# Placing of rope, maxima and stack products, the first maxima store, and 64-row score tiles in an eight-core attention and expert kernel

## The chip, the cores and the metric

The kernel runs on the 8 NeuronCores of one Trainium2 chip, one program for all. Cores 0 to 3 take the first sequence of the batch, cores 4 to 7 the second; each core computes a quarter of a sequence's query rows and all keys and values itself, so the cores exchange nothing. The time is that of the slowest core, in microseconds (us), from the start of an execution to its end. Below, TensorE or PE is the matrix engine, VectorE or DVE the vector engine, ScalarE or ACT the activation engine, POOL is GpSimd, SP is the engine that issues DMAs here.

## What is computed

Three residual steps on x of shape (2, 2048, 256), float32: half an expert layer, causal attention with 16 heads of width 16, half an expert layer again.

```python
def _L0_attn_ref(x, wq, bq, wqc, bqc, wqr, bqr, wkv, bkv, wkr, bkr, wkc, bkc, wv, bv, wo, bo):
    cq = _gelu(x @ wq + bq)
    q_c = cq @ wqc + bqc
    q_r = x @ wqr + bqr
    ckv = _gelu(x @ wkv + bkv)
    k_r = x @ wkr + bkr
    k_c = ckv @ wkc + bkc
    v = (ckv @ wv + bv).reshape(b, s, H, HD).transpose(0, 2, 1, 3)
    q_r = _apply_rope(q_r, cos, sin)
    k_r = _apply_rope(k_r, cos, sin)
    q = _gelu(jnp.concatenate([q_c, q_r], axis=-1)).reshape(b, s, H, HD).transpose(0, 2, 1, 3)
    k = _gelu(jnp.concatenate([k_c, k_r], axis=-1)).reshape(b, s, H, HD).transpose(0, 2, 1, 3)
    scores = jnp.einsum('bhqd,bhkd->bhqk', q, k) * scale
    scores = jnp.where(causal[None, None], -jnp.inf, scores)
    attn = jax.nn.softmax(scores, axis=-1)
    out = jnp.einsum('bhqk,bhkd->bhqd', attn, v)
    return out.transpose(0, 2, 1, 3).reshape(b, s, E) @ wo + bo

def _L0_ffn_ref(x, Wr, br, We, be):
    logits = jnp.einsum('btc,ec->bte', x, Wr) + br
    gates = jax.nn.softmax(logits, axis=-1)
    mask = (gates > 0.5).astype(x.dtype)
    h = jnp.einsum('btc,edc->bted', x, We) + be
    return jnp.einsum('bted,bte->btd', h, mask)

x = x + 0.5 * _L0_ffn_ref(_layernorm(x), ...)
x = x + _L0_attn_ref(_layernorm(x), ...)
x = x + 0.5 * _L0_ffn_ref(_layernorm(x), ...)
```

## The kernel before

Every engine has its queue written out by hand, and each wait is a semaphore count; no scheduler reorders. The stages are the router and the first expert layer (to about 78 us of the span), four blocks of 512 rows, a drain, the attention of four head groups, and the second expert layer.

**Blocks.** For each block n (loop over `NBLK`) TensorE forms the compressed rows (L1083, the block's first product, bank 6), transposes the next block (L1039), and then the plain keys (L1091), values (L1095), plain queries of the core's own rows (L1103) and the rotary parts: keys (L1113) into bank 7 and, into the same bank, own queries (L1121). ScalarE applies gelu and copies. VectorE adds the value bias, writes the query tile `qs0` (L1459) and multiplies the rotary parts by cosine and sine (L1474, L1478), first for the 512 keys, then for the 128 own queries; this is called rope below. The own-query rotation must wait until the key part has been read out of bank 7. POOL adds the two products (L730).

**Split values.** Keys and queries are used as a rounded part (float32r) and a remainder. POOL forms remainders (L735, L741), and "stack" products (L1061, L1062) with 0/1 matrices `selects` put rounded part, rounded part again and remainder onto rows 0 to 47 of each half of the partitions, one half for each of two heads. ScalarE copies the stacked keys to `ks0` (plain heads, in the block) or `ks1` (rotary heads, in the drain), and the stacked rotary queries to `qs1`. Rows 48 and 49 of a half carry the negated row maximum.

**Maxima.** Softmax needs each query row's maximum first. A maxima product (L1051, `ks,qs`) makes 128 x 512 scores in a bank, VectorE reduces it (L1437, or L1440 with the causal mask). `attention_steps` lists them: those of head group 0 stand in the blocks (`EARLY`, three places a block) and in the drain, with the stack products of the rotary keys; those of groups 1 to 3 between the scores of the group before, placed by a planner that keeps a clock for TensorE, VectorE and ScalarE. `m_fold` negates and splits a group's maxima, `m_turn` transposes them (L1165), VectorE copies them (`mrow`, L1498), and SP stores them into rows 48 and 49 (L627). Only then may a group's scores begin.

**Attention.** For each key tile and each pair of heads TensorE makes two score products (L1178), one for each head x, over all 128 partitions: the queries of the other half are zero. Two mask products (L1181) follow, ScalarE takes the exponential (L878), and four value products (L1194), one for each head, write four 32-row strips of bank 6. In the last head group each unit is one key tile; tile steps of the second expert layer (transpositions, projection, router) are put between them.

SP's queue, after the loads for the blocks, holds the loads of the output weights `wo`, `bo` and of the residual rows `x_own` (L615 to L618), behind waits for the stacked queries among others, and then the four maxima stores.

## Time and profile before

| | |
|---|---|
| median of 3 runs | 344.06 us (343.01 to 344.53) |
| profiled execution | 343.07 us |
| its span, slowest core (core 1) | 341.6 us (all cores 337.0 to 341.6) |
| busy share of the span: PE, DVE, ACT, POOL | 79%, 58%, 41%, 16% |
| chain of work that ended last, by engine | PE 69%, DVE 13%, DMA 6%, issue 4%, POOL 3%, ACT 3% |

A row of a timeline gives start, duration, engine, line of the kernel, operation, what it writes and reads, sizes and count, and in brackets the idle time of the engine before it with what ended it. A duration of matmuls includes the modelled end of the last one, so the distance of two starts tells more of the pace. The chain of waits follows the last instruction back to what released it; there a duration is the stretch until the next piece.

### The profile page before, as it was taken

To read this page: it belongs to the slowest core of one execution; us is meant where nothing else is said; L and a number is where in the kernel's file an instruction comes from. 1 tells how busy PE (TensorE), PEld (TensorE's weight loads), DVE (VectorE), ACT (ScalarE), POOL (GpSimd) and SP (SyncE) were. 2 spreads that over 40 slices of the span, in tenths; PEclk is the share of its full clock that TensorE was granted. 3 is DMA by queue.
4 is the path that set the end of the run, shared out by engine and by line. 5 is a ranking of instruction groups with operands and counts; after the bars stand their busy time and mean duration, and the time that the engine had idled before them with its cause. 6 is when DMAs were issued, how large, how long until landed. Compare 5 with 4: busy or idle time off the path is not lost.

```text
span 341.6 us, 4673 instructions; the slowest of 8 cores (337.0 to 341.6 us)
## 1 busy us (share of the span) xinstructions
PE 270.1 (79%) x1671; PEld 173.7 (51%) x1671; DVE 199.1 (58%) x506; ACT 140.6 (41%) x207; POOL 54.7 (16%) x88
## 2 busy tenths in 40 slices
PE   0296159408896969599739999999999899988995
PEld 0232137204563636366426765666567445765673
DVE  1742855600657576867818888888888001227775
ACT  0156200004663634347516455454644577632100
POOL 9710040410132323261000030000000000001000
PEclk9999558955998989969959999999999989989999
DMA  5998640143020100000040000000000000000000
GB/s 157 248 286 198 156 115 0 36 125 124 0 61 3 61 0 0 0 0 2 1 108 3 0 2 3 2 0 5 2 0 2 4 0 2 1 2 1 15 17 31
DMA packets 13211, 15.14 MB, mean 44 GB/s; under 512 B 1926, under 2 KB 10638, under 8 KB 13168
## 3 DMA queue, kind: packets, MB, share of 16 engines
q1 hardware_dynamic: 12800, 14.00, 15.3%
q0 software_dynamic: 384, 0.80, 0.8%
q8 instruction: 15, 0.25, 0.3%
q14 instruction: 12, 0.10, 0.1%
HBM read 11.70 MB, written 3.80 MB: 45 GB/s over the span
## 4 chain that ended last, share of the span: by engine, by line
PE 69%; DVE 13%; DMA 6%; issue 4%; POOL 3%; ACT 3%; SPq 1%; DVEq 0%; POOLq 0%
PE psum L1051 12%; PE psum L1178 11%; PE psum L1194 9%; PE psum L1262 7%; PE psum L974 4%; PE psum L1083 3%; PE psum L959 3%; DMA qs<-mrow 3%; DVE by_sin L1478 2%; DVE qs L1459 2%; PE psum L1095 2%; DMA xs<-xn_d 2%; PE psum L1062 2%; PE psum L1061 2%; PE psum L1181 2%
## 5 line engine op out<-in xcount | busy, mean ns | idle before, releaser
L878 ACT ACTIVATE prob<-psum 128x1024 f32<-128x1024 f32 (+15 forms) x86 | 69.4, 846 | 57.6 <-PE psum L1181 57.4
L1437 DVE TENSOR_REDUCE pmax<-psum 128x1 f32<-128x512 f32 x96 | 61.8, 684 | 21.5 <-PE psum L1051 20.8
L1051 PE MATMUL psum<-ks,qs 128*128 128x512 f32 x160 | 65.5, 471 | 3.3 <-DVE by_sin L1478 0.8
L1178 PE MATMUL psum<-qs,ks 128*128 128x32 f32 (+15 forms) x256 | 53.8, 323 | 8.0 <-DMA qs<-mrow 7.9
L1178 PEld LDWEIGHTS psum<-qs,ks 128*128 128x128 f32 x256 | 44.4, 193 | 19.3 <-DMA qs<-mrow 9.2
L1440 DVE CUSTOM_DVE_ANT_0 unread_max<-psum,mask_q 128x512 f32<-128x512 f32 x64 | 42.5, 687 | 10.8 <-PE psum L1051 10.5
L1194 PE MATMUL psum<-prob,vg 128*17 128x512 f32 (+15 forms) x512 | 38.0, 401 | 0.0
L1051 PEld LDWEIGHTS psum<-ks,qs 128*128 128x128 f32 x160 | 28.1, 195 | 17.6 <-issue 7.8
L1262 PE MATMUL psum<-wet_r,ks 128*128 128x512 f32 x96 | 26.4, 422 | 0.0
L1262 PEld LDWEIGHTS psum<-wet_r,ks 128*128 128x128 f32 x96 | 18.0, 196 | 4.7 <-issue 0.9
L1181 PE MATMUL psum<-mask_right,mask_left 128*128 128x32 bf16 (+1 forms) x172 | 19.5, 192 | 0.0
L1194 PEld LDWEIGHTS psum<-prob,vg 128*17 128x17 f32 x512 | 10.7, 97 | 17.1 <-issue 9.9
L1450 DVE TENSOR_TENSOR vg<-psum,bv_s 128x256 f32<-128x256 f32 x16 | 6.1, 420 | 22.1 <-PE psum L1095 22.1
L940 PE MATMUL psum<-ident,xs 128*128 128x128 f32 x32 | 6.2, 357 | 14.9 <-DVE xs L1280 14.9
L764 POOL TENSOR_TENSOR mhl<-nmax,mhl 128x16 f32<-128x16 f32 x4 | 0.9, 222 | 106.5 <-DVE mhl L1492 106.5
L1039 PE MATMUL psum<-ident,xs 128*128 128x128 f32 x32 | 5.4, 326 | 13.2 <-DMA xs<-xn_d 13.2
L940 PEld LDWEIGHTS psum<-ident,xs 128*128 128x128 f32 x32 | 5.0, 186 | 17.0 <-issue 14.1
L1181 PEld LDWEIGHTS psum<-mask_right,mask_left 128*128 128x128 bf16 x172 | 10.2, 101 | 6.0 <-issue 4.8
L1039 PEld LDWEIGHTS psum<-ident,xs 128*128 128x128 f32 x32 | 4.8, 174 | 15.8 <-issue 15.8
L974 PE MATMUL psum<-wet_r,xh_a 128*128 128x512 f32 x32 | 12.3, 471 | 0.2 <-DVE xl_a L1346 0.2
L845 ACT ACTIVATE ks<-psum,cols_s 128x1024 fp32r<-128x1024 f32 x8 | 8.6, 1111 | 5.4 <-PE psum L1062 5.3
L730 POOL TENSOR_TENSOR gel_r<-by_cos,by_sin 128x640 f32<-128x640 f32 x4 | 6.2, 1539 | 25.7 <-DVE by_sin L1478 25.7
(198 smaller groups left out, 394.2 us busy)
## 6 DMA issues: line engine op xcount, KB each, us to landing
xs<-x_dram SPq DMA_DIRECT2D x4, 512.0 KB, 8.6
wet_s<-wet_dram SPq DMA_DIRECT2D x4, 512.0 KB, 13.4
xn_d<-xs SPq DMA_DIRECT2D x4, 512.0 KB, 9.7
xs<-xn_d SPq DMA_DIRECT2D x4, 512.0 KB, 7.2
cos_s<-cos_t_dram SPq DMA_DIRECT2D x4, 256.0 KB, 3.2
sin_s<-sin_t_dram SPq DMA_DIRECT2D x4, 256.0 KB, 3.8
x_d<-x_dram SPq DMA_DIRECT2D x1, 512.0 KB, 12.7
x_own<-x_d SPq DMA_DIRECT2D x4, 128.0 KB, 4.1
```

What stands on the lines that cost most here:

```text
L878: act.activation(prob[:, prob_slot(g, i), 2 * p:2 * p + 2, 0:unit.width], psum[:, 2 * p:2 * p + 2, 0:unit.width], ACT.Exp, scale=SCALE).th ...
L940: last = pe.transpose(psum[:, 2 * (n % 2) + k, t * P:(t + 1) * P], xn_of(TPB * n + t)[:, k * P:(k + 1) * P], ident[:, :])
L959: last = pe.matmul(psum[0:NE, 4 + n % 2, :], wrt_s[:, k, :], xnT_of(n)[:, k, :], start=(k == 0), stop=(k == KT - 1))
L974: last = pe.matmul(psum[:, q % RING, :], x_of(u, x, k), wet_r[:, w, k, c * BLK:(c + 1) * BLK], start=(n == 0), stop=(n == 3 * KT - 1))
L1051: pe.matmul(psum[:, slot.bank, :], qpair(g, h // 2)[:, h % 2, a * P:(a + 1) * P], kpair(g, h // 2)[:, c * BLK:(c + 1) * BLK], start=True, ...
L1083: last = pe.matmul(psum[:, 6, :], wcq_s[:, k, :], rows[:, k, :], start=(k == 0), stop=(k == KT - 1))
L1178: pe.matmul(psum[:, 2 * p + x, at:at + Q - OWN * j], kpair(g, p)[:, j * P:(j + 1) * P], qpair(g, p)[:, x, OWN * j:Q], start=(at == 0), sto ...
L1181: last = pe.matmul(first_columns(psum[:, 2 * p + x, :], unit), mask_left[:, :], mask_right[:, :].unsqueeze(1).to_broadcast([P, len(unit.ti ...
L1194: last = pe.matmul(psum[h * VW:h * VW + VC, 6, OWN * j:Q], vg[:, j, g * HG + h, :], prob[:, prob_slot(g, i), h, at:at + Q - OWN * j], star ...
L1262: last = pe.matmul(psum[:, q % RING_OWN, :], (xh_e, xl_e)[x][:, k, a * P:(a + 1) * P], wet_r[:, w, k, c * BLK:(c + 1) * BLK], start=(n == ...
L1437: dve.reduce_max(best, psum[:, slot.bank, :], AX_X).then_inc(c_read, 1)
L1440: dve.tensor_tensor_reduce(out=unread_max[:, slot.n % 2, :], in0=psum[:, slot.bank, :], in1=mask_q[:, :], scale=1.0, scalar=LOWEST, op0=AL ...
```

## The change

Five edits:

1. The own-query rotation of block n stands behind the first product of block n+1 (`turned_queries`), and VectorE's own-query part of rope stands at the start of block n+1. The last block's stands right after the loop.
2. VectorE no longer writes `qs0`. ScalarE copies the rounded queries straight into it, a half at a time, and POOL then subtracts on the 16 remainder rows of each half (`low_queries`). The sign columns are gone, and the signs in `SELECTS` with them.
3. Maxima are placed by a table (`PLACED`): in block 3, 5 + 2 + 2 instead of 6 + 3 + 3, none between the key rotation and the stack products. The three left over open the drain. The drain goes by half stacks with two maxima behind each, and the stacked queries come in two halves around the transposition of the maxima.
4. SP issues the first maxima store before it waits for the loads of `wo`, `bo` and `x_own`.
5. In head group 3 the score products read only rows 0 to 49 or 64 to 113, and the mask products rows 0 to 32 or 64 to 96, so that the two heads lie on different 64-row tiles of the array. The mask constants are filled in both halves.

At the end of a block on TensorE, before; names are those of the program, `part0` the split plain keys, `wr2_s` the rotary weights, `wcq_s` the weights of the first product:

```order
L1113 MATMUL psum<-xnT4,wr2_s 128x512 [waits b_by]
L1113 MATMUL psum<-xnT4,wr2_s 128x512
L1051 MATMUL psum<-ks0,qs0 128x512 [waits c_read,b_query,b_stacked] x2
L1061 MATMUL psum<-part0,selects 128x512 [waits c_read,b_low_k]
L1062 MATMUL psum<-part0,selects 128x512
L1121 MATMUL psum<-xnT4,wr2_s 128x128 [waits b_by]
L1121 MATMUL psum<-xnT4,wr2_s 128x128
L1083 MATMUL psum<-xnT_other,wcq_s 128x512 [waits b_gel_q,b_xnT]
```

The same place now (between the first and the last stack products stand six more, as before):

```order
L1075 MATMUL psum<-ks0,qs0 128x512 [waits c_read,b_query,b_stacked] x2
L1149 MATMUL psum<-xnT4,wr2_s 128x512 [waits b_by]
L1149 MATMUL psum<-xnT4,wr2_s 128x512
L1085 MATMUL psum<-part0,selects 128x512 [waits c_read,b_low_k]
L1086 MATMUL psum<-part0,selects 128x512
L1115 MATMUL psum<-xnT_other,wcq_s 128x512 [waits b_gel_q,b_xnT]
L1115 MATMUL psum<-xnT_other,wcq_s 128x512
L1101 MATMUL psum<-xnT4,wr2_s 128x128 [waits b_by]
```

The rotation with its wait for rope (`b_by`) moved behind the next block's first product, and the two maxima from behind the key rotation to ahead of it.

The end of the drain on TensorE, before (`mhl` are the split maxima, `part_q` the split rotary queries):

```order
L1051 MATMUL psum<-ks0,qs0 128x512 [waits c_read] x4
L1061 MATMUL psum<-part_q,selects 128x512 [waits b_stacked,b_low_r]
L1062 MATMUL psum<-part_q,selects 128x512
L1165 MATMUL psum<-ident,mhl 8x128 [waits c_read,c_lo]
L1051 MATMUL psum<-ks0,qs0 128x512 [waits c_read] x8
L1178 MATMUL psum<-qs0,ks0 128x512 [waits s_vpad,b_stacked,c_mst0]
```

And now:

```order
L1085 MATMUL psum<-part_q,selects 128x512 [waits b_stacked,b_low_r]
L1086 MATMUL psum<-part_q,selects 128x512
L1075 MATMUL psum<-ks0,qs0 128x512 [waits c_read] x3
L1194 MATMUL psum<-ident,mhl 8x128 [waits c_read,c_lo]
L1085 MATMUL psum<-part_q,selects 128x512 [waits b_stacked,b_low_r]
L1075 MATMUL psum<-ks0,qs0 128x512 [waits c_read] x8
L1208 MATMUL psum<-qs0,ks0 128x512 [waits s_vpad,b_stacked,c_mst0]
```

Half of the query stacks went ahead of the maxima that follow the fold, half behind the transposition, and one maximum fewer stands there. SP's queue, now:

```order
L614 DMA qs<-mrow 2x2x512 [waits c_read]
L614 DMA qs<-mrow 2x2x512
L551 TENSOR_LOAD count_i [waits s_mask_b,ff_moved,b_stacked,p_count,b_query,b_v]
L629 DMA wo_s<-wo_dram 128x2x256
L630 DMA bo_s<-bo_dram 128x256
L632 DMA x_own<-x_d 32x4x256 x4
```

Before, both rows of this store stood behind the `x_own` loads. The core of the diff:

```diff
+ROW_GROUPS = (G - 1,)
...
-SELECTS = ((0, 0, 1.0), (0, 2, -1.0), (1, 1, 1.0), (2, 0, 1.0), (2, 1, 1.0), (3, 2, -1.0))
+PLACED = ((0, 0, 0), (2, 2, 4), (4, 6, 8), (5, 7, 9))
...
-    for n in range(NBLK):
-        order += [("stack", n)] + last[4 + 3 * n:7 + 3 * n]
-    order += [("m_fold", 0)]
...
+    for n in range(2 * NBLK):
+        order += [("stack", n)] + last[start + 2 * n:start + 2 * n + 2]
+    order += [("m_fold", 0), ("stack_q", 0)]
...
-    for _ in range(4):
+    for _ in range(3):
         take()
-    order += [("stack_q",), ("m_turn", 0)]
+    order += [("m_turn", 0), ("stack_q", 1)]
...
+            for e in STEPS:
+                if e[0] == "m_turn" and not e[1]:
+                    store_maxima(*e[1:])
+
+
             sp.wait_ge(bs["v"], TPB * NBLK)
...
             for e in STEPS:
-                if e[0] == "m_turn":
...
+                if e[0] == "m_turn" and e[1]:
+                    store_maxima(*e[1:])
...
+            def low_queries(n):
+
+                for x in range(2):
+                    rows = slice(HALF * x + 2 * HD, HALF * x + 3 * HD)
+                    query = qs0[rows, :, x, n * OWN_BLK:(n + 1) * OWN_BLK]
+                    pool.wait_ge(bs["high_q"], 2 * n + x + 1)
...
+                    pool.tensor_tensor(query, gel_q[rows, :, :], query.bitcast(F32), ALU.subtract).then_inc(bs["query"], 1)
...
                 low_plain(n)
+                low_queries(n)
                 if n:
                     low_roped(n - 1)
...
-                act.copy(high_q[:, :, :], gel_q[:, :, :]).then_inc(bs["high_q"], 1)
+                for x in range(2):
+                    half = slice(HALF * x, HALF * (x + 1))
+                    act.copy(qs0[half, :, x, n * OWN_BLK:(n + 1) * OWN_BLK], gel_q[half, :, :]).then_inc(bs["high_q"], 1)
...
+            def turned_queries(n):
+
+                pe.wait_ge(bs["by"], BY * n + BY // 2)
+                for k in range(KT):
+                    last = pe.matmul(own_view(psum[:, ROT_BANK, 0:OWN_BLK]), wr2_s[:, k, 0, :],
+                                     own_columns((xnT4, xnT_other)[n % 2][:, k, :]), start=(k == 0), stop=(k == KT - 1))
+                last.then_inc(bs["rot_mm"], 1)
...
                 last.then_inc(bs["cc_mm"], 1)
+                if n:
+                    turned_queries(n - 1)
                 if n + 1 < NBLK:
                     turn_block(n + 1)
...
+            turned_queries(NBLK - 1)
...
-                            pe.matmul(psum[:, 2 * p + x, at:at + Q - OWN * j], kpair(g, p)[:, j * P:(j + 1) * P],
-                                      qpair(g, p)[:, x, OWN * j:Q], start=(at == 0), stop=False, skip_group_check=True)
+                            rows = slice(HALF * x, HALF * x + ROWS_M) if g in ROW_GROUPS else slice(0, P)
+                            pe.matmul(psum[:, 2 * p + x, at:at + Q - OWN * j], kpair(g, p)[rows, j * P:(j + 1) * P],
+                                      qpair(g, p)[rows, x, OWN * j:Q], start=(at == 0), stop=False, skip_group_check=True)
...
+                        rows = slice(HALF * x, HALF * x + OWN + 1) if g in ROW_GROUPS else slice(0, P)
...
             for n in range(NBLK):
                 first, second, third, _ = EARLY[n]
+                if n:
+                    rope(n - 1, 1)
...
-                dve.wait_ge(bs["high_q"], n + 1)
-                for x in range(2):
-                    half = slice(HALF * x, HALF * (x + 1))
-                    dve.scalar_tensor_tensor(out=qs0[half, :, x, n * OWN_BLK:(n + 1) * OWN_BLK], in0=gel_q[half, :, :],
...
+                rope(n, 0)
+            rope(NBLK - 1, 1)
+            dve.wait_ge(bs["gel_q"], G * NBLK)
+            dve.memset(psum[:, 6, :], 0.0).then_inc(s_vpad, 1)
...
-    return mask_q, np.concatenate([left, 0 * left]), np.concatenate([right, 0 * right])
+    return mask_q, np.concatenate([left, left]), np.concatenate([right, right])
```

## Rows read from the trace of the kernel before

**Rows 1.** Timeline of TensorE, 76 to 180 us: the own-query rotations.

```profile
93.60 0.71 PE L1121 MATMUL psum<-xnT,wr_s 128*128 128x128 f32 x4 [1.35 <-DVE by_sin L1478]
...
108.46 1.22 PE L1121 MATMUL psum<-xnT_other,wr_s 128*128 128x128 f32 x4 [3.39 <-DVE by_sin L1478]
...
125.52 1.22 PE L1121 MATMUL psum<-xnT,wr_s 128*128 128x128 f32 x4 [3.22 <-DVE by_sin L1478]
...
144.19 0.71 PE L1121 MATMUL psum<-xnT_other,wr_s 128*128 128x128 f32 x4 [3.64 <-DVE by_sin L1478]
```

**Rows 2.** Chain of waits: first product of block 1 and of block 2.

```profile
94.31 1.72 PE psum L1083 x4
...
109.68 2.60 PE psum L1083 x4
```

**Rows 3.** Windows, block 3: length; busy us of PE, PEld, DVE, ACT, POOL; clock.

```profile
126.73:144.19 17.46, 13.52 (x47) 7.67 (x46) 14.08 (x29) 7.44 (x13) 4.52 (x4) 0.95 0.00 0
```

**Rows 4.** Timeline of VectorE, 76 to 180 us: query products and rope.

```profile
103.86 2.20 DVE L1459 SCALAR_TENSOR_TENSOR qs<-gel_q,cols_s,high_q 64x512 fp32r<-64x512 f32 x2
106.09 0.75 DVE L1474 SCALAR_TENSOR_TENSOR by_cos<-psum,br_s,cos_s 128x512 f32<-128x512 f32 x1
106.87 1.53 DVE L1478 SCALAR_TENSOR_TENSOR by_sin<-psum,br_s,sin_s 64x512 f32<-64x512 f32 x2
...
145.32 0.73 DVE L1478 SCALAR_TENSOR_TENSOR by_sin<-psum,br_s,sin_s 64x128 f32<-64x128 f32 x2
```

**Rows 5.** Groups by line, POOL, 76 to 180 us (busy, mean ns).

```profile
L730 POOL TENSOR_TENSOR gel_r<-by_cos,by_sin 128x640 f32<-128x640 f32 x4 | 6.2, 1539 | 25.7 <-DVE by_sin L1478 25.7
...
L735 POOL TENSOR_TENSOR part<-gel_k,part 128x512 fp32r<-128x512 f32 x4 | 5.1, 1268 | 28.1 <-ACT part L860 28.1
```

**Rows 6.** Timelines of TensorE, ScalarE, VectorE, 76 to 180 us: drain.

```profile
153.16 0.39 PE L1061 MATMUL psum<-ks,selects 128*128 128x512 f32 x1
153.39 0.40 PE L1062 MATMUL psum<-ks,selects 128*128 128x512 f32 x1
...
149.44 1.12 ACT L887 ACTIVATE ks<-psum,cols_s 128x1024 fp32r<-128x1024 f32 x1
...
146.09 2.48 DVE L1437 TENSOR_REDUCE pmax<-psum 128x1 f32<-128x512 f32 x4
```

**Rows 7.** Timelines of VectorE, SP, TensorE, 76 to 180 us: first store.

```profile
165.69 0.68 DVE L1498 CAST mrow<-psum 8x512 fp32r<-8x512 f32 x1 [1.06 <-PE psum L1165]
...
170.58 1.84 SPq L618 DMA_DIRECT2D x_own<-x_d  x4
172.46 1.48 SPq L627 DMA_DIRECT2D qs<-mrow  x2
...
176.41 1.22 PE L1178 MATMUL psum<-qs,ks 128*128 128x512 f32 x2 [6.17 <-DMA qs<-mrow]
```

**Rows 8.** Timelines of TensorE, VectorE, 258 to 300 us: into head group 3.

```profile
267.08 0.48 PE L1178 MATMUL psum<-qs,ks 128*128 128x256 f32 x2
267.41 0.21 PE L1181 MATMUL psum<-mask_right,mask_left 128*128 128x32 bf16 x2
267.55 1.06 PE L1194 MATMUL psum<-prob,vg 128*17 128x320 f32 x16
...
270.62 0.73 PE L1178 MATMUL psum<-qs,ks 128*128 128x512 f32 x2 [1.52 <-DMA qs<-mrow]
...
267.36 0.68 DVE L1498 CAST mrow<-psum 8x512 fp32r<-8x512 f32 x1 [2.86 <-PE psum L1165]
```

**Rows 9.** Timeline of TensorE, 258 to 300 us: inside head group 3.

```profile
281.54 0.95 PE L1194 MATMUL psum<-prob,vg 128*17 128x448 f32 x8
282.42 0.62 PE L1178 MATMUL psum<-qs,ks 128*128 128x384 f32 x2
282.88 0.21 PE L1181 MATMUL psum<-mask_right,mask_left 128*128 128x32 bf16 x2
282.94 0.57 PE L1178 MATMUL psum<-qs,ks 128*128 128x352 f32 x2
```

More of the change, by code:

```diff
@@ L1099, in _ @@
                 values_of(1)
+                for e in second:
+                    maxima(e)
                 pe.wait_ge(bs["gel_k"], n + 1)
@@ L1107, in _ @@
                 values_of(3)
-                for e in second:
+                for e in third:
                     maxima(e)
@@ L1114, in _ @@
                 last.then_inc(bs["rot_mm"], 1)
-                for e in third:
-                    maxima(e)
                 stack_plain(stack)
-                pe.wait_ge(bs["by"], BY * n + BY // 2)
-                for k in range(KT):
-                    last = pe.matmul(own_view(psum[:, ROT_BANK, 0:OWN_BLK]), wr2_s[:, k, 0, :], own_columns(rows[:, k, :]),
-                                     start=(k == 0), stop=(k == KT - 1))
-                last.then_inc(bs["rot_mm"], 1)
+            turned_queries(NBLK - 1)
             readers = {"t_turn": (d_att, 1), "t_heads": (d_attT, 1), "t_proj": (d_x2, 1), "t_rows": (fe["high"], 1),
@@ L1444, in _, with values_of @@
+            def values_of(n, half):
+                for t in range(2 * half, 2 * half + 2):
+                    dve.wait_ge(bs["v_mm"], TPB * n + 2 * half + 2)
+                    dve.tensor_tensor(vg[:, TPB * n + t, :, 0:HD],
+                                      psum[:, half, (t % 2) * E:(t % 2 + 1) * E].rearrange("p (h w) -> p h w", h=H),
+                                      bv_s[:, :].rearrange("p (h w) -> p h w", h=H), ALU.add).then_inc(bs["v"], 1)
             for n in range(NBLK):
```

126 lines of the change are left out of this document (63 added, 63 removed).

## The prediction

> **What bounds the kernel now.** I read the page's chain of waits first: TensorE holds 69% of it, VectorE 13%, DMA 6%, so the question is where the tensor queue stands still. The timeline of each engine from 76 to 180 us answers it. Each of the four blocks ends with TensorE waiting for VectorE's rope before it may run the own-query rotation: 1.35, 3.39, 3.22 and 3.64 us [rows 1]. Behind two of the three long waits the products that follow run slowly, as at the lower of the clock's levels (1.2 and 2.4 GHz): the rotation takes 1.22 instead of 0.71 us [rows 1] and the next block's first product 2.60 instead of 1.72 [rows 2]; the granted clock is 0.95 of full on the mean of block 3 [rows 3]. No engine fills a block: in the last one VectorE has 14.08 of 17.46 us, ScalarE 7.44, POOL 4.52 [rows 3]. It is a ring of waits.
>
> Next comes the drain, from the last rope product (145.32 + 0.73 = 146.05) [rows 4] to the copy of the first maxima (165.69 + 0.68 = 166.37) [rows 7]: 20.3 us. Then nothing but a store: scores start at 176.41, and TensorE idled 6.17 us for it [rows 7]. From there on the tensor queue is nearly full until the scores end.
>
> **Blocks.** The own-query rotation of block n moves behind the first product of block n+1. Rope's first part (0.75 + 1.53 = 2.3 us [rows 4]) starts when the key rotation ends; TensorE then still has eight stack products, 8 x 0.23 = 1.86 us at the spacing of [rows 6], and 1.72 us of the next block's first product [rows 2]: 3.6 us of cover for 2.3. It holds only if VectorE is free by then: the two query products ahead of rope (2.20 us in [rows 4], where POOL ran beside them) leave VectorE, and the maxima are placed ahead of the key rotation. So three waits go, and the last becomes about 0.45, as no next block hides it (2.3 - 1.86). Gains: 1.35 + 3.39 + 3.22 + 3.64 - 0.45 = 11.15. With no idle stretch the clock should stay up: two first products 0.88 us less each, two rotations 0.51 less each: 2.8. Three maxima leave the last block, 3 x 0.23 = 0.7. Sum **-14.6**.
>
> What is late next? The work taken off VectorE lands on ScalarE (two half-height copies for one cast, about 0.6 us more a block, in a block of 12 to 13 of which it fills 7.44 [rows 3]) and on POOL: two subtractions on 16 rows, 512 elements long. No row shows 16 rows on POOL. A subtraction of 128 x 512, 1.27 us [rows 5], is the nearest; the bounds are 0.5 and twice that, 2.5. I take 1.27, as the length along the free axis is the same. POOL's block is then 4.5 [rows 3] + 2 x 1.27 = 7.1 us. The subtraction of the roped parts waits behind the new ones, and ScalarE's copies ahead of both; in the last block POOL is done about 1 us before the next sum needs it. POOL can slow VectorE where both read SBUF: of the two products in [rows 4] the 2.20 us are against about 1.53 for two of that shape. For four blocks with more POOL work I add **+1.0** (0 to 2).
>
> **Drain.** Now 16 + 3 maxima and eight half stacks. Its start is serial: sum on POOL, gelu and casts on ScalarE, first stack copy, which began at 149.44 and took 1.12 [rows 6], so 3.4 + 1.1 = 4.5 us after the last rope product; TensorE needs that copy before its third half stack. From there a half is four products (0.93 us) and two maxima (0.48), 1.41 us, over the 1.24 that VectorE needs for two (2.48 for four [rows 6]) and the 1.12 of ScalarE. Six more: 8.5. Then on VectorE two maxima, the fold (counted as one) and three maxima at 0.62 and the copy at 0.68: 4.4. Sum 17.4 against 20.3, **-2.9** (0 to -5). Before, stack products and maxima came in longer runs, and each engine waited in turn.
>
> **Store.** SP's queue now holds the first store ahead of the loads of the output weights and residual rows, which occupied SP until 170.58 + 1.84 = 172.4 [rows 7]. The loads now stand behind the store's wait; nobody needs them until the fold of head group 1, over 20 us later. The price of a bare store comes from the last head group: copy done at 267.36 + 0.68 = 268.04, scores at 270.62, 2.6 us [rows 8]. What is late next is TensorE's own eight maxima ahead of the scores: VectorE must have read five, 5 x 0.62, plus one product, 3.3 us. The exponential's table load lies beside them. From copy to scores was 10.0, becomes 3.3: **-6.7** (-5.5 to -7.4).
>
> **Head groups 0 to 2.** One maximum more lies in them (+0.23), and the transposition of the last maxima now stands behind a group of 256-wide scores: 267.55 - 267.08 = 0.47 [rows 8]. TensorE idles there already (1.52), so it counts in full: **+0.7** (-1.0 to +1.5: in the old trace the scores at 176.41 began slowly, 1.22 against 0.73 us [rows 7, 8]; now VectorE begins 1.5 us behind instead).
>
> **Last head group.** Its 64 score products, 272 columns wide on average, cost 0.45 ns a column by the stack products (0.23 us for 512 [rows 6]): 7.8 us of a tensor queue that is full here. On two row tiles the pair writes two banks and could run side by side; no row of this trace shows row tiles. The nearest rows show four column tiles: eight products of 448 columns start at 281.54 and the next group at 282.42, 0.88 us [rows 9], where one after another they would take 8 x 0.43 x 448/512 = 3.0 us (0.43 is a quarter of 1.72 [rows 2]): 3.4 of 4. So two tiles give 1.7, saving 41%: 3.2; the bounds are 0 and half, 3.9. The masks save 0.4 (0 to 0.9, at 0.06 us a pair [rows 9]). Against it stands a change of tiling: masks followed by column-tiled products space them 0.14 us (267.41 to 267.55 [rows 8]), by scores of their own kind 0.06 [rows 9], so a change costs 0.08. I count 16 added changes, where transpositions and projections of the finished tiles stand beside scores: +1.3 (0 to 3). Net **-2.3** (-4.8 to +3). The feed-forward part behind it moves along.
>
> The Trainium skill (TensorEngine Tiling (Array Packing), Tiling Modes) says that a change of tiling mode drains the array, which speaks against mixing 64-row scores with 128-row products. The 0.14 against 0.06 us agrees that it costs something. The same page (Theoretical Speedup) gives up to twofold for a contraction of at most 64; by it alone the group would gain 3.9 and not 3.2 us. No run shown yet has row tiles.
>
> **Sum.** -14.6 + 1.0 - 2.9 - 6.7 + 0.7 - 2.3 = -24.8. The profiled execution took 343.07 (span 341.6): 318.3. It lies 1.0 under the median of 344.06; in that measure about **319**.
>
> **Rivals.**
> (1) The row tiles do not pair, or the changes of tiling eat the gain: the group costs 1.3 instead of -2.3, 3.6 more: 323. For it: products on other tilings stand between at 16 places. Against: column tiles do overlap.
> (2) The clock falls in the drain. If the short waits at its start are enough, products take 1.22/0.71 = 1.7 times as long [rows 1]: 0.7 x 8 x 1.41 = 7.9 more, 327. For it: TensorE waits about 1 us there twice. Against: the 1.35 us wait left the rotation at 0.71.
> (3) POOL's subtractions take 2.5 us: 2 x 1.25 less the slack of 1.0 in the last block, and as much again where the drain waits for the last roped parts: 321 to 323.
> (4) Slower than before: POOL takes over each block. Its block is 4.5 + 2t; from t = 4.2 it exceeds the 12.9 us that the last block is left with (17.46 less 3.64, 0.88 and 0.7, plus 0.7 for the rotation moved in), and each further us costs 8 over four blocks. The gain is gone and 1.7 more lost at t = 7.5, six times the 1.27: 346. For it: 16 rows of a strided tile have no row here. Against: POOL's sums and subtractions go with their length, 640 elements in 1.54 and 512 in 1.27 [rows 5].
> (5) The blocks stay in step with rope (VectorE late with maxima, so that rope ends after the next first product): half of the 11.15 stays, 325.
>
> **Chances.** Forecast 0.62, (1) 0.16, (2) 0.07, (3) 0.07, (4) 0.03, (5) 0.05. The low end takes the tiles at their best (-2.5), no POOL contention (-1.0) and a fast start of the scores (-1.0): 314. The high end takes in (1), (3), (5) and most of (2): 327. A measurement of this kernel tells 0.5%, 1.7 us, from no change. Faster by more than that: all but (4) and a remnant, 0.94; within 0.02; slower 0.04.
>
> **What would show it.** Right: the four rotations start without a wait but the last; first products of 1.72 us; last rope product near 131; copy of the first maxima near 149; scores of head group 0 at 152, right behind their eight maxima; pairs in the last head group starting together. Wrong: a POOL subtraction on 16 rows well over 1.3 us, stack products spaced 0.43 in the drain, or score pairs one after another.

## The result, and the profile after

Median of 4 runs 315.71 us (315.01 to 316.96), the kernel before beside it 343.53 (342.59 to 344.53): a ratio of 0.919, 95% interval 0.915 to 0.924. The profiled execution took 315.09 us; its span is 313.6 us on the slowest core (core 4), 306.9 to 313.6 over all.

The stages below run from one row to the next: the first product of block 0, the end of the last rope product, the end of the copy of the first maxima, the first scores, the first scores of head group 3, the first chunk of the last expert layer, the end. "Predicted" is the prediction's term (blocks: -14.6 + 1.0).

| us | start | blocks | drain | store | groups 0 to 2 | group 3 | tail |
|---|---|---|---|---|---|---|---|
| before, core 1 | 79.7 | 66.3 | 20.3 | 10.0 | 94.2 | 31.8 | 39.2 |
| changed, core 4 | 78.8 | 51.0 | 17.2 | 3.6 | 93.4 | 31.8 | 37.8 |
| difference | -0.9 | -15.3 | -3.1 | -6.4 | -0.8 | 0.0 | -1.4 |
| predicted | 0 | -13.6 | -2.9 | -6.7 | +0.7 | -2.3 | 0 |
| all cores, before | | 66.3 to 68.1 | 19.1 to 20.4 | 9.6 to 11.3 | 94.2 to 95.2 | 30.6 to 31.8 | 37.8 to 39.2 |
| all cores, changed | | 50.2 to 51.3 | 17.2 | 3.6 to 3.7 | 93.3 to 93.4 | 28.3 to 31.9 | 37.8 |

The sum, 28.0 us, came out 3.2 better than the 24.8 forecast, and one term is missing on the core that sets the time: head group 3. Of the 3.2, start and tail give 2.3. The forecast left both at 0. The start differs by 3 to 4 us from core to core in either kernel, and the tail by 1.4 before the change and in most other runs below, so this part is luck. The page's chain of waits, by engine, has shifted towards TensorE (69% and VectorE 13% before):

```profile
PE 74%; DVE 10%; DMA 6%; POOL 4%; issue 4%; ACT 2%; SPq 0%; POOLq 0%; DVEq 0%
```

First the parts that came as forecast. "Warm" below means at the upper clock level, 2.4 GHz.

TensorE at the end of blocks 2 and 3, changed kernel, core 4 (columns as in [rows 1]):

```profile
114.48 1.88 PE L1115 MATMUL psum<-xnT_other,wcq_s 128*128 128x512 f32 x4
116.19 0.61 PE L1101 MATMUL psum<-xnT,wr_s 128*128 128x128 f32 x4
...
118.83 0.47 PE L1075 MATMUL psum<-ks,qs 128*128 128x512 f32 x1 [1.09 <-DVE pmax L1468]
...
127.92 0.71 PE L1101 MATMUL psum<-xnT_other,wr_s 128*128 128x128 f32 x4 [0.44 <-DVE by_sin L1487]
```

The first product starts at 114.48 and the rotation 1.71 us behind it with no idle time, where [rows 1] show 3.22. The last rotation waits 0.44, as worked out (0.45). One new wait of 1.09 us appeared: the fifth maxima of block 3 now stand where VectorE is still in rope's second part.

VectorE and POOL, same core, block 3:

```profile
125.56 0.75 DVE L1483 SCALAR_TENSOR_TENSOR by_cos<-psum,br_s,cos_s 128x512 f32<-128x512 f32 x1 [0.33 <-PE psum L1149]
126.34 1.53 DVE L1487 SCALAR_TENSOR_TENSOR by_sin<-psum,br_s,sin_s 64x512 f32<-64x512 f32 x2
...
124.29 2.70 POOL L756 TENSOR_TENSOR qs<-gel_q,qs 16x512 fp32r<-16x512 f32 x2 [1.40 <-ACT qs L892]
```

VectorE now waits for the key rotation (0.33 us), not the other way round. Two 16-row subtractions take 2.70 us, 1.28 each on the mean of all eight: 16 rows cost what 128 do. Rope's products kept the 0.75 and 1.53 of [rows 4] while POOL worked beside them.

Drain and store, same core: TensorE, then VectorE, then SP:

```profile
134.12 0.50 PE L1085 MATMUL psum<-ks,selects 128*128 128x512 f32 x1 [0.40 <-ACT ks L911]
145.29 0.60 PE L1194 MATMUL psum<-ident,mhl 128*8 128x128 f32 x4 [0.86 <-DVE pmax L1471]
147.84 2.92 PE L1075 MATMUL psum<-ks,qs 128*128 128x512 f32 x5 [0.33 <-DVE pmax L1471]
150.59 0.63 PE L1208 MATMUL psum<-qs,ks 128*128 128x512 f32 x2
...
146.28 0.68 DVE L1534 CAST mrow<-psum 8x512 fp32r<-8x512 f32 x1
...
146.98 1.48 SPq L614 DMA_DIRECT2D qs<-mrow  x2
149.70 0.38 SPq L629 DMA_DIRECT2D wo_s<-wo_dram  x1
```

These answer to [rows 6, 7]. The only idle times that the timeline marks in the drain for a copy or a maximum are 0.40 and 0.86 us. The store goes at 146.98, the loads behind it, and the scores start at 150.59 with no wait for the store. They are warm: 0.63 us for what took 1.22 at 176.41 in [rows 7].

Head group 3 on the slowest core, 4, TensorE:

```profile
243.99 0.80 PE L1208 MATMUL psum<-qs,ks 50*128 50x512 f32 x2 [1.82 <-DMA qs<-mrow]
244.59 0.25 PE L1212 MATMUL psum<-mask_right,mask_left 33*128 33x32 bf16 x2
244.77 1.91 PE L1225 MATMUL psum<-prob,vg 128*17 128x288 f32 x16
...
257.49 0.43 PE L1208 MATMUL psum<-qs,ks 50*128 50x352 f32 x2
257.76 0.19 PE L1212 MATMUL psum<-mask_right,mask_left 33*128 33x32 bf16 x2
```

The same place on core 1:

```profile
243.76 0.50 PE L1208 MATMUL psum<-qs,ks 50*128 50x512 f32 x2 [1.81 <-DMA qs<-mrow]
244.09 0.20 PE L1212 MATMUL psum<-mask_right,mask_left 33*128 33x32 bf16 x2
244.22 1.06 PE L1225 MATMUL psum<-prob,vg 128*17 128x288 f32 x16
```

And TensorE's busy time and granted clock (the column behind the bracket) in stretches of both cores:

```profile
core 1: us, PE busy (x), PEclk, DMA share, GB/s
...
244.00:248.00 4.00, 3.44 (x42) 1.00 0.02 4
...
core 4: us, PE busy (x), PEclk, DMA share, GB/s
...
244.00:248.00 4.00, 4.00 (x28) 0.50 0.02 4
248.00:252.00 4.00, 4.00 (x28) 0.50 0.00 0
252.00:256.00 4.00, 4.00 (x30) 0.73 0.00 0
```

Both cores idle 1.8 us for the last maxima store. Core 1 goes on at 2.4 GHz: 0.33 us from a score pair to its mask, 28.4 us for the group. Core 4 goes on at 1.2 GHz for some 10 us (two stretches at 0.50 and half of the third): 0.60 for the same pair, 1.91 us for value products that take 1.06, 31.8 us for the group. Cores 1, 3, 5 and 7 stayed up, 0, 2, 4 and 6 fell. Once warm, core 4's pair of 352 columns also starts its mask 0.27 us later (257.49 to 257.76).

### The profile page after: what moved, and what is told of

It is laid out like the page before. It is cut to its first block, busy times and chain, and to the rows that moved or that the text cites. A ratio compares the mean times of both kernels' runs of the same rounds, so it can differ in the third digit from the quotient of the medians.

```text
span 313.6 us, 4694 instructions; the slowest of 8 cores (306.9 to 313.6 us)
## 1 busy us (share of the span) xinstructions
PE 258.8 (83%) x1671; PEld 166.2 (53%) x1671; DVE 192.3 (61%) x498; ACT 143.2 (46%) x213; POOL 64.4 (21%) x96
## 4 chain that ended last, share of the span: by engine, by line
PE 74%; DVE 10%; DMA 6%; POOL 4%; issue 4%; ACT 2%; SPq 0%; POOLq 0%; DVEq 0%
PE psum L1075 12%; PE psum L1208 12%; PE psum L1225 11%; PE psum L1293 7%; PE psum L998 4%; PE psum L1115 3%; PE psum L983 3%; PE psum L1129 2%; PE psum L1149 2%; PE psum L1085 2%; PE psum L1086 2%; DMA qs<-mrow 2%; DMA xs<-xn_d 2%; PE psum L1063 2%; PE psum L1212 1%
## 5 line engine op out<-in xcount | busy, mean ns | idle before, releaser
L903 ACT ACTIVATE prob<-psum 128x1024 f32<-128x1024 f32 (+15 forms) x86 | 69.0, 845 | 51.4 <-PE psum L1212 51.3
L1075 PE MATMUL psum<-ks,qs 128*128 128x512 f32 x160 | 61.9, 448 | 2.8 <-DVE pmax L1468 1.1
L1208 PE MATMUL psum<-qs,ks 128*128 128x32 f32 (+28 forms) x256 | 49.0, 337 | 2.1 <-DMA qs<-mrow 2.0
L1208 PEld LDWEIGHTS psum<-qs,ks 128*128 128x128 f32 (+1 forms) x256 | 40.7, 195 | 14.8 <-ACT prob L903 6.2
L1225 PE MATMUL psum<-prob,vg 128*17 128x512 f32 (+15 forms) x512 | 39.6, 415 | 0.0
L1075 PEld LDWEIGHTS psum<-ks,qs 128*128 128x128 f32 x160 | 27.1, 189 | 14.4 <-issue 7.1
L1293 PE MATMUL psum<-wet_r,ks 128*128 128x512 f32 x96 | 25.2, 407 | 0.0
L1225 PEld LDWEIGHTS psum<-prob,vg 128*17 128x17 f32 x512 | 10.8, 98 | 17.6 <-issue 10.6
L1212 PE MATMUL psum<-mask_right,mask_left 128*128 128x64 bf16 (+2 forms) x172 | 18.8, 197 | 0.0
L1212 PEld LDWEIGHTS psum<-mask_right,mask_left 128*128 128x128 bf16 (+1 forms) x172 | 9.6, 100 | 4.8 <-issue 3.4
L684 POOL TENSOR_TENSOR rstd<-mean_var,eps_s 128x4 f32<-128x4 f32 (+1 forms) x8 | 1.8, 227 | 48.5 <-DVE mean_var L1564 45.4
L756 POOL TENSOR_TENSOR qs<-gel_q,qs 16x512 fp32r<-16x512 f32 x8 | 10.2, 1281 | 5.9 <-ACT qs L892 5.3
```

Of the source, the lines that this page charges most:

```text
L756: pool.tensor_tensor(query, gel_q[rows, :, :], query.bitcast(F32), ALU.subtract).then_inc(bs["query"], 1)
L903: act.activation(prob[:, prob_slot(g, i), 2 * p:2 * p + 2, 0:unit.width], psum[:, 2 * p:2 * p + 2, 0:unit.width], ACT.Exp, scale=SCALE).th ...
L1075: pe.matmul(psum[:, slot.bank, :], qpair(g, h // 2)[:, h % 2, a * P:(a + 1) * P], kpair(g, h // 2)[:, c * BLK:(c + 1) * BLK], start=True, ...
L1208: pe.matmul(psum[:, 2 * p + x, at:at + Q - OWN * j], kpair(g, p)[rows, j * P:(j + 1) * P], qpair(g, p)[rows, x, OWN * j:Q], start=(at == 0 ...
L1212: last = pe.matmul(first_columns(psum[:, 2 * p + x, :], unit), mask_left[rows, :], mask_right[rows, :].unsqueeze(1).to_broadcast([rows.sto ...
L1225: last = pe.matmul(psum[h * VW:h * VW + VC, 6, OWN * j:Q], vg[:, j, g * HG + h, :], prob[:, prob_slot(g, i), h, at:at + Q - OWN * j], star ...
```

## Experiments

**Theory.** The three placement edits gain where they stand, in the blocks by freeing VectorE ahead of rope. Row tiles save 2.3 us of head group 3, but only at the full clock, and the wait ahead of the group lets the clock fall. **Rivals:** changes of tiling eat the row tiles' gain; the rotation's new place breaks the ring by itself; POOL's new work costs every block.

The stages of all runs, lowest to highest of the eight cores in the profiled execution, in us; ratio to the kernel before with its 95% interval:

| kernel | blocks | drain | store | groups 0 to 2 | group 3 | tail | median | ratio |
|---|---|---|---|---|---|---|---|---|
| changed | 50.2–51.3 | 17.2 | 3.6–3.7 | 93.3–93.4 | 28.3–31.9 | 37.8 | 315.71 | 0.919 (0.915–0.924) |
| A no row tiles | 50.3–51.3 | 17.2 | 3.6–3.7 | 93.3–93.4 | 30.7–32.1 | 37.8–39.2 | 315.77 | 0.922 (0.920–0.924) |
| B store behind loads | 50.2–51.3 | 17.2 | 9.1–10.1 | 94.8–96.2 | 28.4–33.2 | 37.8–39.1 | 322.74 | 0.941 (0.938–0.944) |
| C rotation back | 52.6–53.1 | 17.2 | 3.6–3.7 | 93.3–94.8 | 29.1–30.6 | 37.8 | 315.54 | 0.921 (0.919–0.923) |
| D wait filled | 50.1–51.4 | 17.1–17.2 | 3.6–3.7 | 93.4–94.8 | 28.3–28.5 | 37.8–39.3 | 311.69 | 0.910 (0.908–0.912) |
| E load back on VectorE | 57.7–59.0 | 17.6–17.9 | 3.6–3.8 | 93.3–94.8 | 29.2–30.4 | 37.8 | 321.70 | 0.940 (0.936–0.943) |
| F = C and E | 64.9–67.3 | 17.2–18.8 | 3.6–3.7 | 93.3–93.4 | 28.4–31.8 | 37.7–37.8 | 329.09 | 0.963 (0.960–0.967) |
| G = F, late maxima | 72.2–73.6 | 17.2–17.6 | 3.6–3.8 | 93.3–94.7 | 29.5–33.3 | 37.8 | 336.25 | 0.986 (0.980–0.992) |
| H POOL doubled | 50.1–51.3 | 18.6–18.7 | 3.6–3.7 | 93.3–94.7 | 28.4–31.9 | 37.8–39.2 | 315.61 | 0.922 (0.919–0.925) |
| I = D, no row tiles | 50.6–51.3 | 17.1–17.2 | 3.6–3.7 | 93.3–93.4 | 30.6–30.8 | 37.8–39.2 | 315.51 | 0.921 (0.917–0.925) |
| J = D, rotation back | 51.9–53.1 | 17.2 | 3.6–3.7 | 93.4–94.9 | 28.3–28.4 | 37.8–39.3 | 314.82 | 0.918 (0.914–0.922) |
| K = D, drain in runs | 50.3–51.3 | 19.2–19.3 | 3.6–3.7 | 93.4–94.8 | 28.3 | 37.8–39.2 | 314.89 | 0.920 (0.916–0.923) |
| L = D, all row tiles | 50.4–51.3 | 17.2 | 3.7 | 92.8–97.1 | 28.3–28.5 | 37.8–39.1 | 312.71 | 0.912 (0.908–0.916) |

### Head group 3 and the clock

**A, no row tiles.**

```diff
-ROW_GROUPS = (G - 1,)
+ROW_GROUPS = ()
```

> The changed kernel with score and mask products of head group 3 back on all 128 rows; all else is kept. Theory (row tiles save 2.3 us on a core whose clock stays at full, and nothing where the clock falls behind the store wait, since there the slow stretch then lasts about 9 instead of 4 to 5 us): head group 3, from its first scores to the first chunk of the expert layer, takes 30.6 us on cores with the clock at 1.0 and 31.8 on cores where it falls, the stretch at 0.50 is 4 to 5 us again, and the time stays within 1 us of the changed kernel's 315.7. Rival A (changes of tiling eat the gain everywhere): 28.4 us stays on the full-clock cores. Rival B (the tiles gain 2.3 us on the slowest core too, and another part lost it): 318.0.

The time did not move (315.77 against 315.71, and the intervals of the ratios overlap): in this kernel these runs can't tell the worth of the row tiles from nothing. The group takes 30.7 to 30.9 us where the clock held (cores 5 and 6) against 28.3 to 28.4, and 31.9 to 32.1 where it fell, against 29.2 to 31.9. Rival A and rival B fall.

The slow stretch behind the wait is what differs, as the theory has it. Without row tiles TensorE spent about 3.4 us at 1.2 GHz on each core where the clock fell, six here and four in the kernel before. With row tiles and the wait left open (the profiles of the changed kernel, B, C and E to H) it spent 3.4 us on 12 cores, 6.8 on 28 and 10 or more on 6, and the clock held on 10. A stretch of 6.8 us costs the group about 2.2 us (30.3 to 30.6 for 28.3), one of 10 us 3.5. So a core can lose more than the tiles save, but most lose less.

**D, the wait filled.** Ahead of the first scores of head group 3:

```diff
                     if i == 0 and p == 0:
+                        if g == G - 1:
+                            pe.wait_ge(c_exp, count_scores(g, i, p) - 2)
+                            for x in range(8):
+                                pe.matmul(psum[:, x % 2, :], ks1[:, 0, 0:P], ks1[:, 0, 0:BLK], start=True, stop=True,
+                                          skip_group_check=True)
                         pe.wait_ge(c_mst[g], 16 * MSTORES)
```

> The changed kernel with eight products of 128x512 more on TensorE (about 1.85 us at full clock) in the wait for the last maxima store, ahead of the first scores of head group 3; they write a score bank that the scores then overwrite. Theory (the idle stretch of 1.8 us there lets the clock fall on some cores, and the fall costs what the row tiles save): granted clock 1.0 on all cores from 240 to 256 us, head group 3 takes 28.3 to 28.6 us on every core, 312.5 to 313.5 in all, 0.7 to 1.0% below the changed kernel. Rival (the clock falls for another reason than the idle stretch): some cores still at 0.50, 315 to 317. Rival (the added products delay the scores): head group 3 grows by up to 1 us on all cores.

TensorE on core 4, and then its granted clock:

```profile
242.13 2.07 PE L1203 MATMUL psum<-ks 128*128 128x512 f32 x8
244.13 0.50 PE L1213 MATMUL psum<-qs,ks 50*128 50x512 f32 x2
```

```profile
core 4: us, PE busy (x), PEclk, DMA share, GB/s
240.00:244.00 4.00, 4.00 (x36) 1.00 0.02 4
244.00:248.00 4.00, 3.53 (x41) 1.00 0.02 4
```

Behind the wait the clock is 1.00 on all eight cores, the group takes 28.3 to 28.5 us on each, and the kernel 311.69 us, below the 312.5 to 313.5 expected: products whose result nobody reads make it 1% faster. It is the fastest kernel of this study, and beats both kernels compared here. The four other runs with the wait filled (I to L) show no fall there on any core either. The idle stretch was the cause of the fall.

**I, the wait filled and no row tiles** (both edits above):

> The filled wait (eight products in the wait ahead of head group 3), with score and mask products of that group back on all 128 rows. Theory (with the clock held up, row tiles save 2.3 us on every core): head group 3 takes 30.5 to 30.7 us on all cores, 313.7 to 314.3 in all, 2.0 to 2.6 above the filled kernel with row tiles (311.7). Rival (the filled wait gained by itself, and row tiles add nothing): 311.7.

30.6 to 30.8 against 28.3 to 28.5 us on every core: with the clock held up, row tiles are worth 2.3 us. The median, 315.51, differs by 3.8, more than that and more than expected, because the slowest core here also has a tail of 39.1 us (below).

### The blocks

**C, the rotation back at the block's end**, the queries still off VectorE:

```diff
-                if n:
-                    turned_queries(n - 1)
...
                 stack_plain(stack)
-            turned_queries(NBLK - 1)
+                turned_queries(n)
...
-                if n:
-                    rope(n - 1, 1)
...
                 rope(n, 0)
-            rope(NBLK - 1, 1)
+                rope(n, 1)
```

> The changed kernel with the own-query rotation and its part of rope back at the end of each block; the queries stay off VectorE and the maxima stay where the change put them. Theory 1 (TensorE waited because VectorE came to rope late, with maxima and query products ahead of it): each block's rotation waits 0.45 us, as the last one of the changed kernel does, three more waits, 317 us, +1 to +2. Theory 2 (the ring is broken by moving the rotation, and VectorE's load is second): three waits of over 2 us with slow first products behind them, 323 to 326.

TensorE at the end of block 2, core 5:

```profile
116.99 0.71 PE L1101 MATMUL psum<-xnT,wr_s 128*128 128x128 f32 x4 [0.65 <-DVE by_sin L1485]
117.54 1.88 PE L1115 MATMUL psum<-xnT_other,wcq_s 128*128 128x512 f32 x4
```

Theory 2 falls. Without its new place the rotation waits 0.65 us, not 3.22 as in [rows 1], and the next product stays warm. The blocks grew by some 2 us, as three waits of 0.65 make, and the time did not grow, which misses theory 1's 317 us as well: this profile's group 3 took at most 30.6 us. **J** repeats it on top of the filled wait:

> The filled wait, with the own-query rotation back at each block's end. Theory (the rotation's place costs 1.7 us in the blocks, 52.7 against 51.0, and the run without the filled wait hid that in the clock of head group 3): 313.2 to 313.6. Rival (what the blocks lose is given back later): 311.7.

314.82 against 311.69, blocks about 2 us longer, and above the 313.2 to 313.6 expected. The rest of the difference is clock again: 94.8 us in groups 0 to 2 and 39.3 in the tail on the slowest core.

**E, a load like the removed one back on VectorE**, the rotation left in its new place (`spare_q` is read by nobody):

```diff
                 for e in third:
                     maxima(e)
+                dve.wait_ge(bs["high_q"], 2 * n + 1)
+                dve.wait_ge(p_float, 6 + 2 * n)
+                for x in range(2):
+                    half = slice(HALF * x, HALF * (x + 1))
+                    dve.scalar_tensor_tensor(out=spare_q[half, :, :], in0=gel_q[half, :, :], scalar=cols_s[half, 4:5],
+                                             in1=gel_q[half, :, :], op0=ALU.mult, op1=ALU.add).then_inc(p_float, 1)
```

> The changed kernel with the load that VectorE lost put back at its old place: two products of 64x512 a block ahead of rope, behind ScalarE's first query copy, into a tile that nobody reads. The rotation stays moved. Theory (TensorE waited because VectorE came late to rope; the moved rotation gives 1.7 us of cover, of which rope needs 0.45): rope's first part starts 1.3 to 1.9 us later a block, the rotation waits 0 to 0.6 us, the blocks take 52 to 55 instead of 51 us, 316.5 to 320. Rival (the load counts in full in every block, as the late VectorE delays the next block's maxima too): four times 2.2, 324.

VectorE and TensorE in block 3, core 1:

```profile
129.40 2.65 DVE L1516 SCALAR_TENSOR_TENSOR spare_q<-gel_q,cols_s 64x512 f32<-64x512 f32 x2
...
134.45 1.22 PE L1102 MATMUL psum<-xnT_other,wr_s 128*128 128x128 f32 x4 [2.73 <-DVE by_sin L1488]
```

The blocks took 58.9 us on the median core, 7.9 more: over the theory's range and under the rival's. The pair of products lasted 2.65 us (3.57 in block 0) and not the 1.5 to 2.2 assumed, so rope came too late even for the moved rotation, which waited 1.68, 1.21, 1.21 and 2.73 us, the last with a slow rotation (1.22) behind it. The pair removed by the change had lasted 1.53, 2.20, 1.69 and 1.52 us (core 1), 6.9 in all against 11.5 here, as POOL's new subtractions run beside this one. So 7.9 us is an upper bound for what the removed load was worth.

**F** has both edits:

> As the run with the two products back on VectorE, and the own-query rotation back at each block's end too. Theory (either edit alone would hide most of the waits, both together are needed to bring them back): the rotation waits 0.6 + 1.5 to 2.2 us in each block, with slow products behind some of the waits, the blocks take 60 to 64 us, 325 to 328. Rival (the two edits count each for itself): 1.7 for the rotation and what the load alone costs, blocks 54 to 56 us, 317 to 321.

```profile
126.22 0.71 PE L1102 MATMUL psum<-xnT,wr_s 128*128 128x128 f32 x4 [2.92 <-DVE by_sin L1486]
```

This is the rotation of block 2 on core 6; the four waits are 3.38, 2.93, 2.92 and 2.73 us. The blocks take 64.9 to 67.3 us, above the theory's 60 to 64, and the kernel 329.09: 14 to 16 us more in the blocks, where the two edits alone cost 2 and 7.9. That is about as long as before the change, though with a heavier pair and with maxima placed better. So the rotation's place is worth 2 us with VectorE free and 6 to 10 with it loaded; taking the pair away is worth up to 7.9 with the rotation moved, and up to 12 to 15 (F against C) with it at the block's end. **G** also puts the last two maxima of each block back behind the key rotation:

```diff
-                for e in third:
-                    maxima(e)
                 after(pe, bs["by"], BY * n)
...
+                for e in third:
+                    maxima(e)
                 stack_plain(stack)
```

> As the run before it, and the last two maxima products of each block back behind the key rotation, so that VectorE must read them before rope. Theory (rope starts another 1.3 to 1.5 us later, as in the kernel before): rotations wait 3 us and more in blocks 1 to 3, the blocks take 64 to 66 us as before the change, 329 to 331. Rival (the place of the maxima is worth nothing beside the other two): as without this edit, 325 to 328.

On core 4 the rotation of block 2 reads

```profile
128.34 1.22 PE L1102 MATMUL psum<-xnT,wr_s 128*128 128x128 f32 x4 [4.29 <-DVE by_sin L1486]
```

with waits of 3.38, 4.25, 4.29 and 2.85 us and slow rotations behind the first three. Another 5 to 9 us: the place of the two maxima matters as much. It was tried on top of F alone, not by itself. G ends above the theory, and its blocks lie 4 to 7 us above those of the kernel before. Its pairs on VectorE take 11.8 us in all against 6.9, which would account for most of that; no run tests it.

**H, each POOL subtraction made twice**, the first time into an unread tile:

```diff
+                    pool.wait_ge(p_float, 6 + 2 * n + x)
+                    pool.tensor_tensor(spare_q[rows, :, :], gel_q[rows, :, :], query.bitcast(F32), ALU.subtract
+                                       ).then_inc(p_float, 1)
                     pool.tensor_tensor(query, gel_q[rows, :, :], query.bitcast(F32), ALU.subtract).then_inc(bs["query"], 1)
```

> The changed kernel with each 16-row subtraction on POOL made twice, once into a tile that nobody reads: 2.7 us more a block on POOL, as if one took 2.7 instead of 1.35 us. Theory (POOL has 1.1 us of slack in the last block and 2.2 where the next block's maxima wait for the queries): 1.6 at the drain's start and up to 0.5 in each of blocks 1 to 3, 317.3 to 319. Rival (POOL sets the pace of each block): four times 2.7 less little, 325 to 326. Rival (POOL's work slows VectorE by the port they share): rope's two products above 1.6 us and maxima above 0.62.

POOL and TensorE at the end of block 3 and in the drain, core 1:

```profile
129.57 1.28 POOL L767 TENSOR_TENSOR ks<-gel_r,ks 128x512 fp32r<-128x512 f32 x1
...
131.42 1.56 POOL L740 TENSOR_TENSOR gel_r<-by_cos,by_sin 128x640 f32<-128x640 f32 x1
...
135.66 0.50 PE L1089 MATMUL psum<-ks,selects 128*128 128x512 f32 x1 [1.89 <-ACT ks L915]
```

POOL's last sum starts late, at 131.42 behind its own queue, and the drain grows by 1.4 us, at its start, as reckoned (1.6). The blocks did not grow at all, and rope's products stayed at 0.75 and 1.53. The median, 315.61, did not show the 1.4 and lies below the 317.3 to 319 expected: on this run's slowest core group 3 took 29.4 us and groups 0 to 2 94.7, together 1.1 less than the 31.8 and 93.4 of the changed kernel.

### Store, drain, and row tiles everywhere

**B, the first store back behind the loads:**

```diff
-            for e in STEPS:
-                if e[0] == "m_turn" and not e[1]:
-                    store_maxima(*e[1:])
...
-                if e[0] == "m_turn" and e[1]:
+                if e[0] == "m_turn":
```

> The changed kernel with the first maxima store back behind the loads of the output weights and residual rows in SP's queue. Theory (the store was held by ScalarE's last copy of the stacked queries and by 2.8 us of loads): loads from 149.7 to 152.5 us, then the store, first scores about 3.95 us later at 156.4 instead of 150.6, with 0.5 us more for slow first products: 321.5 to 322.5, +6. Rival (the drain's new order alone made the store early, so that only the 2.8 us of loads count): 318.5. Rival (the later store only moves a wait from head group 1's output fold): 316.

TensorE on core 2:

```profile
154.08 1.22 PE L1203 MATMUL psum<-qs,ks 128*128 128x512 f32 x2 [5.57 <-DMA qs<-mrow]
```

The store costs 9.1 to 10.1 us again, TensorE idles 5.57 us and starts slowly (1.22), which adds 1.4 to 2.8 us to groups 0 to 2, where the theory had 0.5. The median, 322.74, lies 0.2 above the theory's range; both rivals fall.

**K, the drain in longer runs** (with the wait filled): both halves of a block's stack products, then four maxima.

```diff
-    for n in range(2 * NBLK):
-        order += [("stack", n)] + last[start + 2 * n:start + 2 * n + 2]
+    for n in range(NBLK):
+        order += [("stack", 2 * n), ("stack", 2 * n + 1)] + last[start + 4 * n:start + 4 * n + 4]
```

> The filled wait, with the drain in longer runs: both halves of a block's stack products, then four maxima, as against one half and two maxima. Theory (the alternation is what the drain gained, TensorE and VectorE wait in turn without it): the drain takes 18.5 to 20.2 instead of 17.2 us, 313 to 315. Rival (the gain came from the halved query stacks and from the maxima moved out of the block, the alternation is worth nothing): 17.2 to 17.5 us, 311.7 to 312.

```profile
137.14 0.47 PE L1075 MATMUL psum<-ks,qs 128*128 128x512 f32 x1 [0.41 <-DVE pmax L1473]
140.57 0.47 PE L1075 MATMUL psum<-ks,qs 128*128 128x512 f32 x1 [0.41 <-DVE pmax L1473]
```

Each fourth maxima product waits 0.41 us for a bank that VectorE has not read (core 1), a period of 3.43 us where two halves take 2 x 1.40 in the changed kernel. The drain takes 2.1 us more; the alternation is two thirds of what it gained.

**L, row tiles in all head groups** (`ROW_GROUPS = tuple(range(G))`, with the wait filled):

> The filled wait, and score and mask products of all four head groups on 64-row tiles. Theory (pairs run side by side there too, 7.8 us of score products a group shrink by a third, and 40 maxima on 128 rows a group cost up to 0.08 us for each change of tiling): head groups 0 to 2 take 88 to 92 instead of 93.4 us, 306.5 to 310.5. Rival (changes of tiling eat it, since nearly every pair stands beside maxima on 128 rows): 93.4 to 98 us, 311.7 to 316.

TensorE in head group 1, core 1, this kernel:

```profile
187.86 0.50 PE L1213 MATMUL psum<-qs,ks 50*128 50x448 f32 x4
188.20 0.20 PE L1217 MATMUL psum<-mask_right,mask_left 33*128 33x64 bf16 x2
188.34 0.50 PE L1075 MATMUL psum<-ks,qs 128*128 128x512 f32 x1
188.77 0.50 PE L1213 MATMUL psum<-qs,ks 50*128 50x416 f32 x4
```

The changed kernel, same place and core:

```profile
189.59 0.80 PE L1208 MATMUL psum<-qs,ks 128*128 128x448 f32 x4
190.24 0.23 PE L1212 MATMUL psum<-mask_right,mask_left 128*128 128x64 bf16 x2
190.31 0.47 PE L1075 MATMUL psum<-ks,qs 128*128 128x512 f32 x1
190.62 0.70 PE L1208 MATMUL psum<-qs,ks 128*128 128x416 f32 x4
```

Four scores shrink from 0.65 to 0.34 us. Masks to maxima grow from 0.07 to 0.14, and one maximum up to the next scores from 0.31 to 0.43. With what follows, a unit takes 4.12 instead of 4.18 us from value products to value products, and the three groups 92.8 to 92.9 instead of 93.4 on seven cores. On core 0 the granted clock was 0.57 from 150 to 162 us, and they took 97.1. No gain over D (312.71 against 311.69, overlapping intervals). The theory falls; the rival's time is met, with the groups just below its 93.4 us: the changes of tiling eat the gain, and no more. The Trainium skill (TensorEngine Tiling (Array Packing), Tiling Modes) says that a change of tiling mode drains the array; these rows agree, with 0.07 and 0.12 us.

## Why the prediction was right, and where it was not

**Blocks: right in the sum and in its condition, not in the weight of the move.** -14.6 forecast, -15.3 measured, the waits gone as listed. The prediction had the move do it, by 3.6 us of cover, "only if VectorE is free by then". The runs turn the weight round: with VectorE free, cover is hardly needed, and the move is worth 2 us (C, J). The rest came from VectorE: the pair off it is worth up to 7.9 us with the rotation moved (E), and the maxima ahead of the key rotation 5 to 9 where neither other edit helps (G). How the 13 us divide between these two stays open, as E to G carry a heavier pair than the one removed.

**Contention +1.0: wrong, it was 0.** POOL's doubled work (H) left VectorE's products as they were. The clue lay in the operands, and in the trace of the kernel before. The pair of query products, which reads both operands from SBUF, took 2.20 us with POOL beside it for most of the time ([rows 4]) and 1.52 with POOL idle (core 1, block 3):

```profile
139.67 1.52 DVE L1459 SCALAR_TENSOR_TENSOR qs<-gel_q,cols_s,high_q 64x512 fp32r<-64x512 f32 x2
```

Rope reads PSUM and one table, and its two half-height products of the same 64x512 stayed at 1.53 us with POOL at work nearly all along (H). The Trainium skill (GPSIMD Engine Reference, Key points) says that GpSimd shares its SBUF interfaces with VectorE, and that VectorE's instructions with two SBUF inputs contend for them; these numbers agree. The change took away VectorE's only such pair in the blocks.

**POOL's 16 rows: right.** 1.28 us for the 1.27 taken. Rival (3) is priced by H: 1.4 us once, in the drain, and nothing in the blocks.

**Drain and store: right in size.** -3.1 for -2.9 and -6.4 for -6.7; K and B give 2.1 and about 6 of them back. The other 1.0 of the drain goes with the clock, which the step did not name. Before, on core 1, the drain's first stack products start 0.43 us apart (147.49, 147.91, 148.34), at the lower level behind the last rotation's 3.64 us wait, and its later ones 0.23 apart as in [rows 6]. Now the first are 0.23 apart too (130.25, 130.48, 130.71 on core 4). On the two old cores where the slow part was shorter (3 and 7) the drain took 19.1 to 19.2 us, about what K takes.

**Head groups 0 to 2: wrong sign,** -0.8 for +0.7. The step counted the transposition's 0.47 us in full and left out the slow start of the old scores, which it named and put only into the range. The idle time for the last store grew by 0.30 (1.82 against 1.52 in [rows 8]), and the first scores are warm. In other runs a slow start there costs 1.3 to 1.4 (94.7 or 94.8 against 93.4).

**Last head group: the step that failed.** "Net -2.3" was the right price at the full clock (28.3 for 30.6; pairs of 352 columns start their masks 0.27 us later and not 0.42, a saving of 36% where 41% was taken; the 0.4 us that this takes off the scores' share came back from masks and changes of tiling, which no run separates), and I gives the same 2.3 with the clock held. But the step priced the group at one clock throughout, though [rows 8] show the idle 1.52 us ahead of it. The kernel before already slowed there: on core 1 the first pair of scores, at 270.62, still took 0.73 us, as on the cores whose clock held, and the next pair of the same size 1.22, with a granted clock of 0.59 around it:

```profile
272.82 1.22 PE L1178 MATMUL psum<-qs,ks 128*128 128x512 f32 x2
...
271.00:275.00 4.00, 4.00 (x27) 0.59 0.02 4
```

The kernel ends with its slowest core, and on that core the clock fell: measured 0.0. From the value products at 254.41 on, core 4 gained 1.5 us on core 1 of the kernel before, and lost 1.5 ahead of them: some 10 us at the lower level, where the old core 1 had granted clocks of 0.59 and 0.98 in two stretches of 4 us, which makes 3.4. That the idle time makes the clock fall is shown (D), and that the slow stretch lasts longer with row tiles on most cores too (A). Why some cores fall and others don't behind the same 1.8 us, and why the stretch is longer, stays open. That it took the whole 2.3 us in this execution is chance: the group took up to 31.9 us here and at most 30.6 in C's.

**Tail: not forecast,** -1.4. Before, core 1's first chunk ran slowly behind an idle 0.43 us; the row before the change and the one after (core 4, behind 0.37):

```profile
302.37 2.85 PE L1262 MATMUL psum<-wet_r,ks 128*128 128x512 f32 x6
```

```profile
275.83 1.67 PE L1293 MATMUL psum<-wet_r,ks 128*128 128x512 f32 x6
```

Six products took 2.85 us, and now 1.67. In D five of eight cores have the slow start again (39.1 to 39.3 us). It was not filled in any run, so what it would give is not shown, and that the profiled execution is free of it is luck.

**Rivals.** (1) fell as a mechanism, as the tiles do pair, though its effect, no gain from them, is what the slowest core showed. (2) fell in the drain; its cause, the clock behind a short wait, came one stage later than it was looked for. (4) and (5) fell; E and F are what (5) describes, with VectorE late, and cost 6 and 13 us.

## What to carry to other kernels

Where two engines wait for each other in turn, take the load off the one that comes late before building cover for its lateness: with VectorE free the moved rotation was worth 2 us, with VectorE loaded (more than before the change) 6 to 10. Price work behind an idle stretch at both clock levels and on the slowest core, and fill the stretch with products into a bank that will be overwritten: 2 us of them were worth 3 to 4 us here (4.0 by the medians, 3.4 by the ratios). When an effect of 1 or 2 us is sought, compare stages core by core; the medians of C and H hid 2 and 1.4 us that their stages show.
